# Plain attentions with score steps in pairs and reciprocals from logarithm and exponential

**Trace summary.** The page is one execution under the profiler, slowest core; times in us unless marked ns, Lnnn a source line. Parts: engine busy times, 40 slices in busy tenths (PEclk is TensorE's granted clock), DMA queues, the critical chain, the costliest instruction groups (busy, mean ns, idle before and its releaser), DMA issues.

```text
span 4035.2 us, 168196 instructions
## 1 busy us (share of the span) xinstructions
PE 3832.7 (95%) x66097; PEld 2653.1 (66%) x66097; DVE 3179.0 (79%) x5648; ACT 2741.4 (68%) x5814; POOL 2538.8 (63%) x3863
## 2 busy tenths in 40 slices
PE   6999999999999999799879999999999999997998
PEld 3677777777777777555447777777777777764554
DVE  6888888888888888446378888888888888884463
ACT  4777777777777777324257777777777777773342
POOL 5777777777777777224367777777777777761252
PEclk9999999999999999869699999999999999998798
DMA  2111111121111111000011111211111111110000
GB/s 71 40 48 42 31 48 42 32 52 36 47 42 31 47 42 32 28 1 1 1 39 32 47 42 32 54 37 48 42 32 47 42 32 52 36 28 11 1 2 11
DMA packets 122377, 139.37 MB, mean 35 GB/s; under 512 B 44300, under 2 KB 66696, under 8 KB 122120
## 3 DMA queue, kind: packets, MB, share of 16 engines
q1 hardware_dynamic: 122248, 137.59, 13.5%
HBM read 35.77 MB, written 1.05 MB: 9 GB/s over the span
## 4 chain that ended last, share of the span: by engine, by line
PE 93%; issue 3%; DVE 2%; ACT 2%; POOL 1%; DMA 0%; ACTq 0%; DVEq 0%; SPq 0%; POOLq 0%
PE QB L631 25%; PE TB L637 18%; PE OB L702 8%; PE SB L676 7%; PE OB L691 7%; PE OB L726 7%; PE QB L839 5%; PE OB L745 3%; PE OB L870 2%; PE TB L843 1%; PE OB L721 1%; PE OB L880 1%; PE TB L709 1%; PE OB L715 1%; PE SB L855 1%
## 5 line engine op out<-in xcount | busy, mean ns | idle before, releaser
L496 POOL TENSOR_TENSOR t<-t 128x512 f32<-128x512 f32 x768 | 979.8, 1276 | 498.5 <-DVE t L1557 493.5
L631 PE MATMUL QB<-wqkv,xst 128*128 128x512 f32 x2304 | 1180.9, 608 | 26.4 <-DVE t L1557 17.6
L520 POOL TENSOR_TENSOR t<-t,rn 128x1024 f32<-128x1024 f32 x384 | 738.7, 1924 | 30.1
L1219 ACT ACTIVATE sq<-QB 128x512 f32<-128x512 f32 x768 | 445.1, 593 | 223.3 <-PE QB L631 170.0
L1554 DVE TENSOR_TENSOR t<-QB,rot 128x512 f32<-128x512 f32 x768 | 514.2, 670 | 32.8 <-ACT sq L1219 30.2
L1557 DVE TENSOR_TENSOR t<-QB,rot 128x512 f32<-128x512 f32 x768 | 522.3, 680 | 5.6 <-POOL t L496 4.9
L1565 DVE TENSOR_REDUCE ss<-sq 128x8 f32<-128x512 f32 x768 | 511.7, 676 | 2.8
L631 PEld LDWEIGHTS QB<-wqkv,xst 128*128 128x128 f32 x2304 | 385.3, 191 | 179.6 <-issue 102.9
L637 PE MATMUL TB<-ident,t 128*128 128x128 f32 x3072 | 415.6, 278 | 5.7 <-ACT qT L1234 2.7
L637 PEld LDWEIGHTS TB<-ident,t 128*128 128x128 f32 x3072 | 334.6, 141 | 112.7 <-issue 87.0
L1247 ACT ACTIVATE pT<-TB 128x512 f32<-128x512 f32 x384 | 208.6, 595 | 232.6 <-PE TB L637 232.6
(11 more groups left out here) (185 smaller groups left out, 7140.6 us busy)
## 6 DMA issues: line engine op xcount, KB each, us to landing
vj<-xs SPq DMA_DIRECT2D x1536, 64.0 KB, 2.0
wqkv<-L_ffn_Wqkv SPq DMA_DIRECT2D x36, 512.0 KB, 3.7
wo<-L_ffn_Wo SPq DMA_DIRECT2D x12, 512.0 KB, 4.3
w<-L_ffn_W SPq DMA_DIRECT2D x12, 341.0 KB, 3.1
w<-L_ffn_W SPq DMA_DIRECT2D x12, 128.0 KB
xs<-L_attn_x SPq DMA_DIRECT2D x8, 128.0 KB, 3.4
tabs<-rotary SPq DMA_DIRECT2D x1, 1024.0 KB, 5.8
out<-xs SPq DMA_DIRECT2D x8, 128.0 KB, 2.5
```

The source lines that it names most:

```text
L496: gp.tensor_tensor(t1[:, g, c, :], t1[:, g, c, :], t2[:, c % 2, :], ALU.add).then_inc(S[f"add{c}"], 1)
L520: gp.tensor_tensor(t, t, r1.unsqueeze(2).to_broadcast([P, 16, DH]), ALU.mult).then_inc(S["kn" if k else "qn"], 1)
L631: pe.matmul(QB[c % 2][:, :], xst[:, g, :], wqkv[:, BATCH * c:BATCH * c + BATCH], start=True, stop=True).then_inc(S[f"qk{c}"], 1)
L1219: act.activation(sq[:, c % 2, :], QB[c % 2][:, :], ACT.Square).then_inc(S[f"sq{c}"], 1)
```

**Starting point.**

| what | before |
|---|---|
| median of three runs | 4021.53 us |
| profiled execution, its time / its span | 4036.98 us / 4035.2 us |
| granted TensorE clock, mean of the span | 0.963 |
| TensorE busy, share of the span | 95% |
| VectorE, ScalarE, GpSimd busy | 79%, 68%, 63% |
| TensorE busy in 1800 to 1900 us (first attention) | 97.82 us, clock 1.00 |
| VectorE, ScalarE, GpSimd busy there | 64.40, 45.06, 49.27 us |
| TensorE busy in 3800 to 3900 us (second attention) | 99.34 us, clock 1.00 |
| VectorE, ScalarE, GpSimd busy there | 61.39, 49.77, 52.37 us |

**Reference program.**

```python
x = x + 0.5 * _L0_ffn_ref(_layernorm(x), ...)      # a stack of six layers
x = x + _L0_attn_ref(_layernorm(x), ...)           # the first plain attention
x = x + 0.5 * _L0_ffn_ref(_layernorm(x), ...)
x = x + 0.5 * _L1_ffn_ref(_layernorm(x), ...)
x = x + _L1_attn_ref(_layernorm(x), ...)           # the second
x = x + 0.5 * _L1_ffn_ref(_layernorm(x), ...)

def _L0_attn_ref(x, ...):                          # 8 heads, two softmaxes a head
    scores = einsum('bqhif,bkhif->ibhqk', qs, ks_) * scale
    atts = softmax(scores)
    att = atts[0] - diff_weight * atts[1]
    o = einsum('bhqk,bkhe->bqhe', att, vs)
    rms = rsqrt(mean(o * o, axis=(-2, -1), keepdims=True) + eps)
    return ((o * rms * norm_w).reshape(b, s, e) @ Wo.T + bo) * (1.0 - diff_weight)

def _L1_attn_ref(x, ...):                          # 16 heads, the values are x @ Wk
    attn = softmax(einsum('bhqd,bhkd->bhqk', q * scale, k * scale))
    return einsum('bhqk,bhkd->bhqd', attn, v).reshape(b, t, e) @ Wo + bo
```

**Patch.** The 16 steps of a sequence become 8 pairs: one call of `scores` now issues both steps of a pair, interleaved so that the four products of a pass lie on four row groups. The next pair waits for both reductions, and both exponentials, of the pair before it. The reciprocals move from VectorE's reciprocal to ScalarE, as exp(-ln d), and VectorE adds one Newton step; the result comes out with its sign turned, and the last subtraction turns it back. The order of the work in a turn is written anew on all engines.

```diff
-                def scores(s, k):
-                    v = k // 4
+                def scores(s, w):
+                    v = w // 2
                     c, h = v // 2, v % 2
                     n = s + 1
                     first, second = n < SEQS, s >= 0
                     if first:
...
-                        if 16 * n + k >= 2:
-                            pe.wait_ge(S["amax"], att(n, 16, k - 1))
+                        if 8 * n + w >= 1:
+                            pe.wait_ge(S["amax"], att(n, 16, 2 * w))
                     if second:
...
-                        if 16 * s + k >= 2:
-                            pe.wait_ge(S["aexp"], att(s, 16, k - 1))
+                        if 8 * s + w >= 1:
+                            pe.wait_ge(S["aexp"], att(s, 16, 2 * w))
                     for t in range(2):
-                        if first:
-                            r = slice(32 * S_ROW[k % 4], 32 * S_ROW[k % 4] + 32)
-                            a = pe.matmul(QB[k % 2][...], qz[r, ...], kp[r, ...], ...)
-                        if second:
-                            r = slice(32 * T_ROW[k % 4], 32 * T_ROW[k % 4] + 32)
-                            b = pe.matmul(TB[k % 2][...], kp[r, ...], qz[r, ...], ...)
+                        for e in range(2):
+                            if first:
+                                g = S_ROW[(2 * w + e) % 4]
+                                r = slice(32 * g, 32 * g + 32)
+                                o = pe.matmul(QB[e][...], qz[r, ...], kp[r, ...], ...)
+                                if t:
+                                    o.then_inc(S["asc"], 1)
+                        for e in range(2):
+                            if second:
+                                g = T_ROW[(2 * w + e) % 4]
+                                r = slice(32 * g, 32 * g + 32)
+                                o = pe.matmul(TB[e][...], kp[r, ...], qz[r, ...], ...)
+                                if t:
+                                    o.then_inc(S["ast"], 1)
...
                 def take_sums(s):            # ScalarE, first attention
...
                     act.activation(sqd[:, 1, :], OB[1][:, :], ACT.Copy).then_inc(S["acps"], 1)
+                    act.wait_ge(S["acps"], s + 1)
+                    act.activation(sqd[:, 2, :], sqd[:, 1, :], ACT.Ln).then_inc(S["arec"], 1)
+                    act.wait_ge(S["arec"], 2 * s + 1)
+                    act.activation(sqd[:, 2, :], sqd[:, 2, :], ACT.Exp, scale=-1.0).then_inc(S["arec"], 1)
+                def inverse(s):              # ScalarE, second attention
...
+                    act.activation(orc, OB[s % 2][:, TOKENS:2 * TOKENS], ACT.Ln).then_inc(S["arec"], 1)
+                    act.wait_ge(S["arec"], 2 * (SEQS + s) + 1)
+                    act.activation(orc, orc, ACT.Exp, scale=-1.0).then_inc(S["arec"], 1)
...
-                def invert(s, half=0):       # VectorE
-                    if kind == DIFF:
...
-                        dve.reciprocal(sqd[:, 2, c], sqd[:, 1, c]).then_inc(S["arec"], 1)
-                    else:
...
-                        dve.reciprocal(orc, OB[s % 2][:, TOKENS:2 * TOKENS]).then_inc(S["arec"], 1)
                 def divide(s):               # second attention
+                    dve.tensor_tensor(osq, OB[s % 2][:, TOKENS:2 * TOKENS], orc, ALU.mult).then_inc(S["amul"], 1)
...
                     dve.tensor_tensor(on[:, 0, :], OB[s % 2][:, 0:TOKENS], orc, ALU.mult).then_inc(S["amul"], 1)
+                    dve.wait_ge(S["amul"], 3 * s + 2)
+                    dve.scalar_tensor_tensor(on[:, 0, :], osq, 2.0, on[:, 0, :], ALU.subtract, ALU.mult).then_inc(S["amul"], 1)
                 def products(s):             # first attention
                     dve.wait_ge(S["arec"], 2 * s + 2)
+                    dve.tensor_tensor(sqd[:, 1, :], sqd[:, 1, :], sqd[:, 2, :], ALU.mult).then_inc(S["aprod"], 1)
                     dve.wait_ge(S["acpo"], s + 1)
-                    dve.tensor_tensor(sqd[:, 3, :], sqd[:, 0, :], sqd[:, 2, :], ALU.mult).then_inc(S["aprod"], 1)
+                    dve.tensor_tensor(sqd[:, 0, :], sqd[:, 0, :], sqd[:, 2, :], ALU.mult).then_inc(S["aprod"], 1)
+                    dve.wait_ge(S["aprod"], 3 * s + 2)
+                    dve.scalar_tensor_tensor(sqd[:, 3, :], sqd[:, 1, :], 2.0, sqd[:, 0, :], ALU.subtract, ALU.mult).then_inc(S["aprod"], 1)
```

More of the change, by code:

```diff
@@ L442, in attention @@
                     if kind == DIFF:
+                        if has(1):
+                            half_sums(i - 1, 15)
                         if has(0):
[L444 to L466, removed]
-                    else:
-                        if has(0):
+                            half_sums(i, 0)
+                            half_sums(i, 1)
+                            half_sums(i, 2)
+                            half_sums(i, 3)
+                            half_sums(i, 4)
+                            half_sums(i, 5)
                             half_sums(i, 6)
@@ L472, in attention @@
                             half_sums(i, 9)
+                            half_sums(i, 10)
                         if has(-3):
@@ L475, in attention @@
                         if has(0):
-                            half_sums(i, 10)
                             half_sums(i, 11)
+                        if has(1):
+                            root(i - 1)
+                        if has(0):
                             half_sums(i, 12)
@@ L480, in attention @@
                             half_sums(i, 14)
[L481 to L488, removed]
+                    else:
+                        if has(1):
+                            half_sums(i - 1, 12)
+                            half_sums(i - 1, 13)
+                            half_sums(i - 1, 14)
+                            half_sums(i - 1, 15)
+                        if has(0):
+                            half_sums(i, 0)
+                        if has(-2):
+                            gather(i + 2)
+                        if has(0):
+                            half_sums(i, 1)
+                            half_sums(i, 2)
+                            half_sums(i, 3)
+                            half_sums(i, 4)
+                            half_sums(i, 5)
+                            half_sums(i, 6)
+                            half_sums(i, 7)
+                            half_sums(i, 8)
+                            half_sums(i, 9)
+                            half_sums(i, 10)
+                            half_sums(i, 11)
             def ffn(q, N0, xb):
@@ L841, in scores @@
-                        if second:
-                            r = slice(32 * T_ROW[k % 4], 32 * T_ROW[k % 4] + 32)
[L843 to L848, removed]
+                        for e in range(2):
+                            if first:
+                                g = S_ROW[(2 * w + e) % 4]
+                                r = slice(32 * g, 32 * g + 32)
+                                o = pe.matmul(QB[e][:, TOKENS * t:TOKENS * t + TOKENS], qz[r, n % 3, h, c, P * t:P * t + P], kp[r, n % 3, c, :],
+                                              start=True, stop=True, skip_group_check=True)
+                                if t:
+                                    o.then_inc(S["asc"], 1)
@@ new lines, in scores @@
+                        for e in range(2):
+                            if second:
+                                g = T_ROW[(2 * w + e) % 4]
+                                r = slice(32 * g, 32 * g + 32)
+                                o = pe.matmul(TB[e][:, TOKENS * t:TOKENS * t + TOKENS], kp[r, s % 3, c, P * t:P * t + P], qz[r, s % 3, h, c, :],
+                                              start=True, stop=True, skip_group_check=True)
+                                if t:
+                                    o.then_inc(S["ast"], 1)
@@ L905, in attention @@
                     if kind == DIFF:
[L906 to L920, removed]
                         if has(2):
@@ L935, in attention @@
                         if has(1):
-                            totals(i - 1, 2)
-                        if has(0) or has(-1):
-                            scores(i, 0)
+                            values(i - 1, 3)
                         if has(0):
@@ L943, in attention @@
                         if has(1):
-                            values(i - 1, 3)
+                            totals(i - 1, 2)
+                        if has(0):
+                            minima(i, 3)
+                        if has(2):
+                            pe.wait_ge(S["aave"], i - 2 + 1)
+                            widen(i - 2)
                         if has(0) or has(-1):
@@ L948, in attention @@
                             totals(i - 1, 3)
-                        if has(2):
-                            pe.wait_ge(S["aave"], i - 2 + 1)
-                            widen(i - 2)
+                        if has(0):
+                            values(i, 0)
```

(185 more changed lines are left out.)

103 lines of the change are left out of this document (15 added, 88 removed).

**Forecast.** TensorE's score time was to shrink until the round of reductions nearly bound each sequence; 22 us saved in the first attention and 4 us in the second, 26 us of 4021.5, gave 3996 us, range 3972 to 4022 us.

**Outcome.** The edit saved 1.4% of the run time.

| | before | after |
|---|---|---|
| median | 4022.65 us (4 runs, 4021.49 to 4034.67) | 3971.65 us (4 runs, 3965.89 to 3974.66) |
| ratio to before, 95% interval | 1 | 0.9859 (0.9844 to 0.9874) |
| profiled execution, time / span | 4036.98 / 4035.2 us | 3965.89 / 3964.1 us |

What follows compares the result with a forecast made beforehand.

Steps and rivals of the forecast that it cites:

- the gain to the pairs: Score steps of both attentions: every pair runs together, which takes about half of the score time off TensorE.
- The price of the round: Both attentions: the next pair waits for both reductions, 2.67 us a pair, 21.4 us a sequence.
- The feared case: In both attentions VectorE and ScalarE work delays the round to 3.4 us a pair, kernel 4072 us; slower 0.10.
- the gain of a sequence: Time saved per sequence: 2.8 us in the first attention, 0.5 us in the second, each times 8 sequences.
- the count of before: Sequence time before, from reductions in 100 us: 62 give 25.8 us (first attention), 72 give 22.2 us (second).
- the price of after: Sequence time after: 21.4 us for eight rounds, plus 1.6 us for VectorE's products in the first attention, 23 us.
- The three products: VectorE, first attention: replace two reciprocals of 1.74 us a sequence, each product about 0.7 us.

**Why the prediction had the direction right and the size and cause wrong.**

The forecast was 3996 us, 26 us less, with 3972 to 4022 us as the range; the kernel took 3971.65 us, 51 us less and just outside it.

**The main cause is the new order of the work, by which every score step has its neighbour beside it in TensorE's queue.** With the new order alone, single steps and old reciprocals, the kernel took 3949.8 us, 0.981 of before. A step uses two row groups, and two neighbours together take 1.09 us, the time of one. Before, half the steps of the first attention and a quarter of those of the second stood alone between other work. Parting as many steps in the new order, four pairs and two pairs, brought back 27.06 and 22.59 us a sequence, against 26.87 and 22.85 before, and 4010.7 us: of the 78 us that the new order alone gives it took about 60, and the other 18 stay unexplained. Neighbours alone are not enough: with three pairs of steps moved together in the old order the first attention stayed at 27.09 us a sequence, since two of the pairs were not ready at the same time.

**The prediction gave the gain to the pairs: each pair runs together, which frees TensorE. That named the right resource and the wrong line of the diff.** The steps needed no pairing in the code: with joint wait and interleaving taken back, and all else as changed, the kernel took 3937.0 us, 0.9777 (0.9749 to 0.9805) of before against 0.9859 (0.9844 to 0.9874) with them. Interleaving alone did nothing (3967.1 us with it taken back and the joint wait kept). The joint wait costs 3967.1 - 3937.0 = 30 us. At the full clock that is 0.68 and 0.37 us a sequence, 8 us for eight sequences; in the profiled executions the beginnings and ends of the attentions, which run partly at 1.2 GHz, make up 20.6 of the 25.4 us between the changed kernel and the one with single steps.

**The price of the round was right.** The prediction let the next pair start when both reductions of this one are done and put that at 2.67 us from pair to pair; a round in the trace took 2.57 us, and the average over whole sequences is 2.82 and 2.62 us. What was missed is that this round is a cost that the change brings and single steps do not have: TensorE idled 7.2 us in four sequences with it and 0.9 us without. The feared case, other work delaying the round to 3.4 us, did not come.

**The mis-sized term is the gain of a sequence.** The saving was added up as the time of a sequence before less the time after, times eight. Before was put at 25.8 and 22.2 us a sequence from the reductions in a window of 100 us, which held no whole number of sequences; from one mark to the next it is 26.87 and 22.85 us. After was put at 23 us and, by the 0.5 us to be saved, at 21.7 us, and is 22.56 and 20.92 us. So a sequence gains 4.31 and 1.93 us where 2.8 and 0.5 were predicted, and eight times that is 49.9 us, near the 51. Of the 24 us missed in this sum some 14 lie in the count of before and 10 in the price of after. That the sum comes so near the measured gain is partly luck: six other kernels, each with parts of the change undone or made alone, gain 11 to 33 us more than eight times their periods.

**The reciprocals counted for less than their own duration.** Two VectorE operations of 1.75 us went, but putting them back into the changed kernel gave 3968.4 us, no difference; where steps are single they are worth 12.8 us (3949.8 against 3937.0 us). The three products that came instead were priced at 0.7 us each and took 0.91 + 1.21 + 0.69 = 2.8 us a sequence.

**What to carry to other kernels.**

When small matmuls on separate row groups are meant to overlap, make them neighbours in TensorE's order and let the other engines free their buffers two and two: here parting the neighbours again took back about 60 of the 78 us that the new order gave. Then leave each its own wait: a joint wait starts both at the later time and cost 30 us. Undo the parts of a change one at a time before keeping them, and count periods from mark to mark.

**What the runs showed of the hardware.**

Matmuls issued later started ahead of earlier ones whose row group was busy: 1831.72 before 1832.01 us in the kernel that issues its steps one after the other, which took 3967.1 us against 3971.7 us interleaved, ratios 0.9857 and 0.9859. The Trainium skill (TensorE: Matmul & The Clock Gate, "The mechanism") says that matmuls on different row groups overlap, which the trace shows too, and that they start strictly in the order of issue, which these start times do not show; the measurement decides.

The new products of two SBUF operands took 0.91 and 1.21 us where the third of the same size took 0.69 us, and the GpSimd addition that began among them took 1.24 us where others take 0.73 us:

```profile
1803.63 1.21 DVE L1722 TENSOR_TENSOR sqd<-sqd 128x512 f32<-128x512 f32 x1
...
1804.91 1.24 POOL L430 TENSOR_TENSOR pr<-t 128x256 f32<-128x256 f32 x1 [0.63 <-ACT t L1316]
...
1809.12 0.73 POOL L430 TENSOR_TENSOR pr<-t 128x256 f32<-128x256 f32 x1
```

Before, the one product of this form took 0.68 us, and the addition that began 0.17 us after it took 1.10 us (1803.49 and 1803.66). The Trainium skill (SBUF — State Buffer, "SBUF: two separate sides") says that VectorE with two SBUF inputs and GpSimd lock a shared port for a whole instruction. The longer times fit that; no run here took the two apart.

The granted clock stayed at 1.2 GHz well into each attention: before, from about 1725 to 1784 us, although TensorE's records fill nearly all of that time, and with the new order alone until about 1759 us from a first step at 1721.4 us.
